# Sums over sources in a sheaf layer: two fp32 matmuls a column for six bf16 ones, 13 one-hot row buffers, wide rows made column by column

## What was changed

A message is no longer split: `wide` and `hot_hi` become fp32, and a column is two fp32 matmuls. `hot_hi` has 13 buffers in place of 4. `wide` is made by one fused VectorE instruction a column (compare the low digit, multiply by the message) in place of whole-block comparison, splitting and three products. The digits that the comparisons read as scalars are copied for each block by ScalarE into a small tile, and ScalarE no longer spreads the low digits over 128 columns.

```diff
-        NR = 4
+        NR = 13
...
-            number, low = sbl("number", [P, NHI], F16), sbl("low", [P, P], BF16)
+            number, low = sbl("number", [P, NHI], F16), sbl("low", [P, NLO, D])
+            digits = [sbl(f"digits{b}", [P, 2, J]) for b in range(2)]
-            bits = sbl("bits", [P, NPIECE, JH, D], BF16)
...
-            lows = [sb(f"sheaf_lows{q}", [P, JH, P], BF16, banks) for q in range(2)]
-            hot_lo = sb("sheaf_hot_lo", [P, JH, P], BF16, banks)
-            wide = [[sb(f"sheaf_wide{b}{q}", [P, NPIECE, JH, P], BF16, banks) for q in range(2)] for b in range(2)]
-            hot_hi = [sb(f"sheaf_hot_hi{q}", [P, NHI], BF16, banks) for q in range(NR)]
+            wide = [[sb(f"sheaf_wide{b}{q}", [P, JH, NLO, D], c=banks) for q in range(2)] for b in range(2)]
+            hot_hi = [sb(f"sheaf_hot_hi{q}", [P, NHI], c=banks) for q in range(NR)]
...
-                        for part in range(NPIECE):
-                            for k in range(2):
-                                mm = e.matmul(pacc[k][:, 0:HH], wide[at.b][half][:, part, col, :],
-                                              hot_hi[(at.b * J + j) % NR][:, k * HH:(k + 1) * HH],
-                                              start=False, stop=False, skip_group_check=True)
+                        for k in range(2):
+                            mm = e.matmul(pacc[k][:, 0:HH], wide[at.b][half][:, col, :, :].rearrange("p t f -> p (t f)"),
+                                          hot_hi[(at.b * J + j) % NR][:, k * HH:(k + 1) * HH],
+                                          start=False, stop=False, skip_group_check=True)
...
-                    def low_digits(at, half):
-                        if at.k > 0:
-                            e.wait_ge(s_lo, at.of(2, half - 1))
-                        e.copy(lows[half][:, :, :],
-                               src_lo[:, bass.ds(at.of(J, half * JH), JH)][:, :, None].to_broadcast([P, JH, P])).then_inc(s_lows, 1)
+                    def digits_of(at):
+                        if at.k >= 2:
+                            e.wait_ge(s_hot, at.of(J, -J))
+                        for t, digit in enumerate((src_lo, src_hi)):
+                            e.copy(digits[at.b][:, t, :], digit[:, at.cols()]).then_inc(s_dig, 1)
...
-                        e.tensor_scalar(hot_hi[(at.b * J + j) % NR][:, :], number[:, :], src_hi[:, bass.ds(at.of(J, j), 1)], None,
+                        e.tensor_scalar(hot_hi[(at.b * J + j) % NR][:, :], number[:, :], digits[at.b][:, 1, j:j + 1], None,
                                         ALU.is_equal).then_inc(s_hot, 1)
...
-                        return [[copied(0), hot], [left(0)], [copied(1)], [left(1)], [spread(0), spread(1), spread(2)]]
+                    def widen(at, half, col):
+
+                        return ch.do(e.scalar_tensor_tensor(
+                            out=wide[at.b][half][:, col, :, :], in0=low[:, :, :],
+                            scalar=digits[at.b][:, 0, half * JH + col:half * JH + col + 1],
+                            in1=sent[:, col, None, :].to_broadcast([P, NLO, D]), op0=ALU.is_equal, op1=ALU.mult))
...
-                            for k, level in enumerate(levels + widened(nxt, half)):
-                                if k == n_msg + 4 and nxt.k >= 2:
-                                    e.wait_ge(s_acc, at.of(J, (half + 1) * JH - J + NR))
+                            for k, level in enumerate(levels):
...
+                            e.sem_inc(s_vfree, 1)
+                            if half == 1:
+                                e.sem_inc(s_msg, 1)
+                            if nxt.k >= 2:
+                                e.wait_ge(s_acc, at.of(J, (half + 1) * JH - J + NR))
+                            if half == 0:
+                                e.wait_ge(s_dig, nxt.of(2, 2))
+                            for col in range(JH):
+                                widen(nxt, half, col)
+                                if cols and col % 3 == 2:
+                                    choose(at, cols.pop(0))
+                            ch.sync()
                             e.sem_inc(s_wide, 1)
```

More of the change, by code:

```diff
@@ L1515, in gnn_kernel @@
             banks = ExitStack()
-            lows = [sb(f"sheaf_lows{q}", [P, JH, P], BF16, banks) for q in range(2)]
-            hot_lo = sb("sheaf_hot_lo", [P, JH, P], BF16, banks)
-            wide = [[sb(f"sheaf_wide{b}{q}", [P, NPIECE, JH, P], BF16, banks) for q in range(2)] for b in range(2)]
-            hot_hi = [sb(f"sheaf_hot_hi{q}", [P, NHI], BF16, banks) for q in range(NR)]
+            wide = [[sb(f"sheaf_wide{b}{q}", [P, JH, NLO, D], c=banks) for q in range(2)] for b in range(2)]
+            hot_hi = [sb(f"sheaf_hot_hi{q}", [P, NHI], c=banks) for q in range(NR)]
             pv, pacc = ([ps(f"sheaf_{n}{q}", [P, 512], banks) for q in range(2)] for n in ("v", "acc"))
             pz = ps("sheaf_z", [P, 4 * 512], banks)
-            s_v, s_w, s_one, s_pool, s_parts, s_gT, s_zc, s_used, s_vc, s_vfree, s_hot, s_acc, s_wide, s_lows = seml(
-                "v", "w", "one", "pool", "parts", "gT", "zc", "used", "vc", "vfree", "hot", "acc", "wide", "lows")
+            s_v, s_w, s_one, s_pool, s_parts, s_gT, s_zc, s_used, s_vc, s_vfree, s_hot, s_acc, s_wide, s_dig = seml(
+                "v", "w", "one", "pool", "parts", "gT", "zc", "used", "vc", "vfree", "hot", "acc", "wide", "dig")
             s_held_dis, = seml("held_dis")
-            s_lo, s_msg, s_held, s_scan, s_begT, s_begT_part, s_run, s_same, s_out = seml(
-                "lo", "msg", "held", "scan", "begT", "begT_part", "run", "same", "out")
+            s_msg, s_held, s_scan, s_begT, s_begT_part, s_run, s_same, s_out = seml(
+                "msg", "held", "scan", "begT", "begT_part", "run", "same", "out")
             s_z = seml(*(f"z{t}" for t in range(4)))
@@ L1676, in copy_vectors, with phase @@
                         e.copy(vec[half].rearrange("p j t f -> p (j t f)"), pv[half][:, 0:JH * 2 * D]).then_inc(s_vc, 1)
-                    def phase(at, part, digits=None):
+                    def phase(at, part):
                         for pair in range(2):
@@ L1688, in phase @@
                                          ACT.Relu, bias=b1[:, 0:1]).then_inc(s_zc, 1)
-                        if digits:
-                            low_digits(*digits)
                         copy_vectors(at, part)
@@ L1722, in step @@
                         if at.k < NB - 1:
-                            phase(at.plus(1), 1, (at.plus(1), 1))
+                            phase(at.plus(1), 1)
                         if at.k < NB - 3:
@@ L1726, in step @@
                         if at.k < NB - 2:
-                            phase(at.plus(2), 0, (at.plus(2), 0))
+                            phase(at.plus(2), 0)
                         put_out(at)
@@ L1730, in step @@
                             runs_of(at.plus(1))
+                        if at.k < NB - 2:
+                            digits_of(at.plus(2))
                     for k in range(2):
+                        digits_of(At(k))
                         begins(At(k))
@@ L1736, in _ @@
                     runs_of(At(0))
-                    phase(At(0), 0, (At(0), 0))
-                    phase(At(0), 1, (At(0), 1))
-                    phase(At(1), 0, (At(1), 0))
+                    phase(At(0), 0)
+                    phase(At(0), 1)
+                    phase(At(1), 0)
                     walk(e, NB, step, head=2, tail=4)
@@ L1755, in _ @@
                     ch.to(e.tensor_scalar(number_i[:, 0:P], number_i[:, 0:P], D.bit_length() - 1, None, ALU.arith_shift_right))
-                    ch.to(e.tensor_copy(low[:, :], number_i[:, 0:P]))
+                    ch.to(e.tensor_copy(low.rearrange("p t f -> p (t f)"), number_i[:, 0:P]))
                     for c0 in range(0, L, NHI):
@@ L1929, in _ @@
                     hold(At(2))
-                    walk(e, NB, step, ch, 2 * 29 + 4, head=2, tail=4)
+                    walk(e, NB, step, ch, 2 * (21 + JH) + 4, head=2, tail=4)
                     e.wait_ge(s_acc, NB * J + NR)
```

## What the kernel has to compute

```python
xs, xd = x[src], x[dst]
# reflection(a, b): relu(concat(a, b) @ W1.T + b1) @ W2.T + b2; householder(v): I - 2 v v^T / |v|^2
F_s = householder(reflection(xs, xd)); F_d = householder(reflection(xd, xs))
L_sd = -jnp.einsum('eki,ekj->eij', F_s, F_d)
coef = deg_inv_sqrt[src] * deg_inv_sqrt[dst]
msg_s = coef[:, None] * jnp.einsum('eij,ej->ei', L_sd, xd)
msg_d = coef[:, None] * jnp.einsum('eji,ej->ei', L_sd, xs)
out = x - jnp.zeros_like(x).at[src].add(msg_s) - jnp.zeros_like(x).at[dst].add(msg_d)
return jax.nn.relu(out)
```

## The kernel as it stood

| what | before |
|---|---|
| median of 3 runs | 9875.4 us |
| profiled execution, own time | 9882.5 us |
| its span in the trace | 9880.7 us |
| mean granted TensorE clock | 0.868 of full speed |
| TensorE busy over the span | 7928.5 us (80%) |
| VectorE busy over the span | 7937.7 us (80%) |
| GpSimd busy over the span | 6715.2 us (68%) |
| ScalarE busy over the span | 2978.2 us (30%) |

### Its profile

How to read it: one execution, slowest core, us unless ns; L and a number is a source line. 1 busy time by engine, 2 the same in 40 slices (tenths; PEclk the granted TensorE clock), 3 DMA queues, 4 the chain that set the end, 5 groups by cost and what they waited for, 6 DMA issues and landing times. The chain is left out here.

```text
span 9880.7 us, 142646 instructions
## 1 busy us (share of the span) xinstructions
PE 7928.5 (80%) x38796; PEld 4014.6 (41%) x39042; DVE 7937.7 (80%) x14574; ACT 2978.2 (30%) x5491; POOL 6715.2 (68%) x6345
## 2 busy tenths in 40 slices
PE   2799983999999638888888889388888888888884
PEld 2455541444444325555555555133333333333332
DVE  8766663888888649889988989388888888888887
ACT  8566650111111112222222222022222222222223
POOL 0577775566666567777777776477777777777775
PEclk9999995888888759999999999688888888888887
DMA  2222221111111111111111111122222222222224
GB/s 82 53 59 59 58 53 28 40 41 41 41 41 41 30 15 18 17 17 16 17 17 17 17 17 14 22 68 68 68 68 68 68 68 68 68 68 68 68 68 125
DMA packets 465107, 463.98 MB, mean 47 GB/s; under 512 B 176369, under 2 KB 364040, under 8 KB 464137
## 3 DMA queue, kind: packets, MB, share of 16 engines
q1 hardware_dynamic: 267401, 342.32, 10.9%
q0 software_dynamic: 197504, 119.78, 8.8%
HBM read 226.11 MB, written 235.54 MB: 47 GB/s over the span
## 5 line engine op out<-in xcount | busy, mean ns | idle before, releaser
L2049 POOL DMA_INDIRECT attn_got<-tab,attn_line x1760 | 2019.5, 1147 | 608.0 <-issue 500.0
L1583 POOL DMA_INDIRECT sheaf_got<-tab,sheaf_idx x1612 | 1838.1, 1140 | 737.7 <-issue 476.0
L1639 PE MATMUL sheaf_acc<-sheaf_hot_hi,sheaf_wide 128*128 128x392 bf16 x9672 | 1928.9, 349 | 299.0 <-DVE sheaf_hot_hi L1803 298.5
L2110 PE MATMUL attn_q<-attn_X,ident 128*128 128x512 f32 x3520 | 1787.6, 655 | 1.2 <-DVE attn_X L2275 1.2
L1639 PEld LDWEIGHTS sheaf_acc<-sheaf_hot_hi,sheaf_wide 128*128 128x128 bf16 x9672 | 962.7, 107 | 1082.5 <-issue 622.0
L1212 POOL DMA_INDIRECT nnconv_got<-tab,nnconv_idx x1116 | 1055.7, 946 | 370.0 <-issue 321.2
L2110 PEld LDWEIGHTS attn_q<-attn_X,ident 128*128 128x128 f32 x3520 | 701.6, 210 | 1137.3 <-issue 1137.3
L2243 DVE TENSOR_TENSOR attn_T<-attn_w,attn_got 128x1024 f32<-128x1024 f32 x880 | 1034.6, 1217 | 124.8 <-PE attn_w L2101 65.6
L704 POOL DMA_INDIRECT gcn_got<-tab,gcn_idx x868 | 851.2, 981 | 307.9 <-issue 258.9
L787 PE MATMUL gcn_acc<-gcn_hot,pieces 128*128 128x512 bf16 x3783 | 890.2, 393 | 70.3 <-DVE gcn_hot L724 53.4
L1803 DVE TENSOR_SCALAR sheaf_hot_hi<-sheaf_number,src_hi 128x784 bf16<-128x784 f16 x1612 | 699.1, 434 | 150.7 <-issue 89.4
(11 more groups left out here) (448 smaller groups left out, 12141.0 us busy)
## 6 DMA issues: line engine op xcount, KB each, us to landing
states<-attn_S SPq DMA_DIRECT2D x110, 1024.0 KB, 4.2
states<-attn_S SPq DMA_DIRECT2D x110, 512.0 KB, 3.0
attn_got<-tab,attn_line POOLq DMA_INDIRECT x1760, 2.4
sheaf_got<-tab,sheaf_idx POOLq DMA_INDIRECT x1612
gcn_key<-src_key SPq DMA_DIRECT2D x62, 384.0 KB
gcn_blk<-src_blk SPq DMA_DIRECT2D x62, 384.0 KB
nnconv_got<-tab,nnconv_idx POOLq DMA_INDIRECT x1116
nnconv_key<-src_key SPq DMA_DIRECT2D x62, 256.0 KB, 3.3
```

The source lines that it names most:

```text
L1583: e.indirect_dma_start(out=got[at.b][:, j, D:D + T2], out_offset=None, in_=tab[2], in_offset=indices(idx[at.b], j)).then_inc(s_got[j // JH ...
L1639: mm = e.matmul(pacc[k][:, 0:HH], wide[at.b][half][:, part, col, :], hot_hi[(at.b * J + j) % NR][:, k * HH:(k + 1) * HH], start=False, sto ...
L2049: e.indirect_dma_start(out=got[at.b][:, 4 * q + n, :], out_offset=None, in_=tab[3], in_offset=indices(ids[:, q, n, :], D + 2)).then_inc(s_ ...
L2110: e.matmul(to, ident[:, :], X[:, q, :, n, :], start=n == 0, stop=False)
```

## Forecast, written ahead of the run

The prediction took TensorE as the limit in the sheaf stage, with VectorE also nearly full. It summed 9,875 + 580 for dearer columns - 100 for hidden idle time = 10,355 us, and named 10,350 us, range 10,150 to 10,600.

## Measured

The kernel now needs 4.4% more time.

| what | before | after |
|---|---|---|
| median (8 runs each) | 9877.93 us | 10313.87 us |
| ratio after to before, 95% interval | | 1.044 (1.0428 to 1.0451) |
| span of the profiled execution | 9880.7 us | 10308.8 us |
| sums over sources, first to last matmul | 3649.1 to 6225.4 us | 3648.4 to 6657.3 us |
| mean granted TensorE clock over the span | 0.868 | 0.891 |

The kernel is 436 us slower. From the first to the last matmul of the sums it takes 3008.9 us in place of 2576.3, 432.6 us more, so nearly the whole loss lies in the sheaf stage.

A forecast was written before the change was run, and what follows sets the result against it.

The forecast's parts named there:

- TensorE's price of a column: Sums of the sheaf stage: a column goes from 1.20 to 1.56 us, about 580 us more over 1,612 columns.
- The idle time that longer matmuls would hide: TensorE's 299 us idle before the sums, nearly all on one-hot rows: longer matmuls hide about 100 us.
- the buffers don't change the order: One-hot rows on VectorE: thirteen buffers leave the order in which it makes them unchanged.
- A fused product: VectorE in the sheaf stage: 13 more a half step, estimated at 0.3 us from the 256-wide row at 0.48.
- a one-hot row in fp32: VectorE's row comparisons in the sheaf stage: writing fp32 takes them from 0.43 to about 0.6 us.
- At most 2 us more a half step: VectorE's added time in the sheaf stage, under TensorE's 4.7 us, so TensorE stays the limit.
- The way to a time that is not slower: Sheaf stage: buffers remove 299 us idle, long matmuls hide drain, ending near 9,850 us; faster 0.04, within 0.2% 0.03.
- about 350 us of drain: Between short matmuls on TensorE: contained in 0.199 us instead of 0.163 at full clock, hidden by long matmuls.

## Review

### Why the prediction was right

**The main cause is TensorE's price of a column.** A column of sums went from six bf16 matmuls at 1928.9 / 9672 = 0.199 us, 1.20 us in all, to four fp32 records at 2393.4 / 6448 = 0.371 us, 1.48 us in all. Over 1,612 columns that is 464.5 us. With this change alone, two fp32 matmuls a column in the kernel as it was, the time rose by 418 us, to 10294.57; the whole change gave 436 us. Direction, place and mechanism were as forecast: 10,350 us was named, 10,313.87 measured.

**The column was priced 0.07 us too high.** The prediction took the fp32 record from the attention layer, 0.508 us for 512 columns, and scaled it to 0.389 us for 392: 1.56 us a column, 580 us in all. It measured 0.371 us, 1.48 us and 464.5 us. The step left out the clock: in the attention layer the granted clock is 0.89 of full; in the sheaf stage it was 0.93 before the change and is 1.00 with the fp32 sums. At full clock four columns in a row took 4.09 us before and 5.47 us after, so at one clock a column costs 4/3 as much. 1.20 us would become 1.60 us, and 1.60 times the stage's clock of 0.93 before the change is 1.49, near the 1.48 us measured: the higher clock gave back a part of what the fp32 matmuls cost. Putting the clock into the scaling would not have been enough, though. 0.389 times 0.89 is 0.346 us, which is what a record takes where sixteen follow on one another (5.53 us); where four stand between the vectors' matmuls it is 1.56 / 4 = 0.39 us of busy time.

**The idle time that longer matmuls would hide was priced too high.** The prediction took back about 100 us of TensorE's 299 us of idle time before the sums; it fell by 16.5 us. These waits come from the order on VectorE: after the first one-hot row it waits for the vectors, and the second row comes only behind the first products, the third behind the reduction. With four rows made before that wait, this idle time went from 282.5 to 0.3 us. That the buffers don't change the order was forecast and held: with 4 buffers instead of 13 the changed kernel took 10306.9 us, with the same 283 us of idle time. The two sizes that were off nearly cancel, 580 - 100 = 480 against 464.5 - 16.5 = 448, so that the forecast came within 36 us is in part luck.

**VectorE was sized well and stayed behind TensorE.** A fused product was estimated at 0.3 us and took 0.288; a one-hot row in fp32 at about 0.6 and took 0.624, after 0.434 in bf16. The Trainium skill, in "VectorE: DVE Perf Modes", section "What auto-detection actually checks", gives a single-source operation within SBUF its four-fold mode only if all tensors have 16 bits with step one, and otherwise a two-fold one, if the outer dimensions are even or equal. The trace agrees in so far as the fp32 row is slower, for the same 784 columns. At most 2 us more a half step was forecast for VectorE; over the stretch of the sums its busy time rose from 2309.6 to 2433.2 us, 1.0 us a half step. Its new work is not free: with six bf16 matmuls a column left on TensorE the changed kernel was 135 us slower than the kernel before. On top of the fp32 matmuls the rest of the change adds only about 19 us (10,313.87 against 10,294.57, with intervals that overlap), as VectorE then has about 3 us of each half step to spare.

**The way to a time that is not slower did not open.** The prediction's strongest way there needed the buffers to remove all 299 us of idle time, and about 350 us of drain (the end of a short matmul, which a longer one would hide) to vanish; it put the end near 9,850 us, though its own terms, 9,875 + 580 - 299 - 350, add up to 9,806. The buffers removed nothing. Even when VectorE made four one-hot rows before its wait for the vectors, which brought this idle time to 0.3 us, the time fell by only 75 us, to 10238.77, since 228 us of waiting turned up before the next matmuls, those of the hidden layer. And the difference between 0.199 us a bf16 matmul and the 0.163 that the prediction put for the full clock was not drain alone: the clock before the change stood at 0.92 to 0.94, and at full clock 24 of them in a row took 4.09 us, 0.170 each.

### What to carry to other kernels

When two engines are both near full, price the change on each, and expect the total to go by the larger one: here the fp32 matmuls alone cost 418 us, the rest of the change alone, mostly VectorE's, 135 us, and both together 436 us, not 553. A duration taken from another stage needs the granted clock of both stages beside it, and whether its matmuls follow on one another or stand between others. A wait for a buffer's contents isn't shortened by more buffers if the producer issues them in an order that something else holds up; and if it is removed, look for the next wait of the same loop before counting its time as won.

### What the runs showed of the hardware that was not expected

TensorE's clock rose with the fp32 sums, though its idle time before them hardly fell (299.0 to 282.5 us). Before the change, after an idle time of 1.35 us in front of the second column of a half step, three columns ran at a granted clock of 0.66 and the next four at 1.00. The two stretches, before the change:

```profile
5010.30:5015.00 4.70, 4.70 (x22) 2.07 (x22) 4.59 (x16) 0.00 (x0) 2.94 (x3) 0.66 0.13 8
5015.90:5020.00 4.10, 4.10 (x29) 2.28 (x25) 3.74 (x12) 3.26 (x3) 0.00 (x0) 1.00 0.01 2
```

and the like stretch after it, which follows an idle time of 1.52 us and holds another of 0.56 us:

```profile
5019.40:5024.20 4.80, 4.24 (x12) 2.07 (x12) 4.77 (x11) 0.00 (x0) 3.58 (x5) 1.00 0.29 59
```

A mean of 0.66 is a mixture of the two levels, 1.2 and 2.4 GHz; after the change the clock stayed at 2.4 GHz. It goes with the matmuls and not with VectorE's work: between 4950 and 5450 us it was 0.99 in the old kernel with two fp32 matmuls a column, and 0.89 in the new one with six bf16 matmuls. That the kind of matmul is the cause isn't shown, since the longest waits differ as well: between 4450 and 5950 us the longest wait before the sums was 3.8 us in the old kernel and 4.2 us in the new one with bf16 sums, and 1.8 us in both with fp32 sums. Why the clock stayed up behind a wait of 1.52 us and fell behind one of 1.35 us is not settled by these runs.

The Trainium skill, in "TensorE: Matmul & The Clock Gate", section "What's actually happening", says that "the default state is throttled, and activity releases the throttle". The rows before the change agree in so far as the low clock stands behind a wait and the full one behind a stretch of matmuls; the row after it shows a wait that did not bring the clock down.
